# Quantisation scales of VectorE split over two places of neighbouring pair steps, and pair dots one pair later, in a recurrent layer kernel

**Profiler page.** How to read it: one execution, slowest core, us unless ns; L and a number is a source line. 1 busy time by engine, 2 the same in 40 slices (tenths; PEclk the granted TensorE clock), 3 DMA queues, 4 the chain that set the end, 5 groups by cost and what they waited for, 6 DMA issues and landing times.

```text
span 489.9 us, 6240 instructions
## 1 busy us (share of the span) xinstructions
PE 386.6 (79%) x1377; PEld 234.2 (48%) x1377; DVE 440.6 (90%) x1689; ACT 278.2 (57%) x571; POOL 359.1 (73%) x290
## 2 busy tenths in 40 slices
PE   6879788878897797885957998789778487585966
PEld 2244236354543354562444646464555164264845
DVE  5889999999994997949999999899997999999994
ACT  4376993885698258854595368554654235243411
POOL 3643529929779949798699967897798859967742
PEclk9988998969985998899888995789758655675795
DMA  5233835331942096068404841183405610301143
GB/s 126 35 74 87 172 61 127 69 63 34 210 86 48 6 227 118 1 145 179 81 16 105 186 107 24 44 181 89 86 1 136 134 23 0 87 22 21 45 107 86
DMA packets 158250, 42.20 MB, mean 86 GB/s; under 512 B 141379, under 2 KB 156163, under 8 KB 158214
## 3 DMA queue, kind: packets, MB, share of 16 engines
q1 hardware_dynamic: 156390, 41.36, 40.0%
q10 hardware_dynamic: 1824, 0.46, 0.4%
HBM read 22.40 MB, written 19.14 MB: 85 GB/s over the span
## 4 chain that ended last, share of the span: by engine, by line
DVE 36%; PE 25%; POOL 14%; ACT 13%; issue 6%; DMA 4%; ACTq 1%; SPq 0%; POOLq 0%; DVEq 0%
DVE R L1523 7%; PE PJ L2003 6%; DVE S L1712 4%; DVE MP L1687 4%; POOL PQ L653 4%; DVE D_B L1702 4%; DVE D_B L1694 4%; PE PJ L2015 3%; DVE VP L1631 3%; DVE D_B L1638 3%; POOL ZR L728 2%; PE GATE_B L2041 2%; DVE S L1723 2%; PE T_B L2065 2%; DVE HID L1482 1%
## 5 line engine op out<-in xcount | busy, mean ns | idle before, releaser
L2003 PE MATMUL PJ<-XC,w_tap 128*128 128x512 f32 x184 | 91.4, 642 | 5.4 <-ACT XC L958 3.3
L653 POOL TENSOR_TENSOR PQ<-S,Q 128x2048 f32<-128x2048 f32 (+5 forms) x26 | 72.8, 2830 | 1.7 <-DVE S L1723 1.7
L1687 DVE TENSOR_TENSOR MP<-S,K_B 128x256 f32<-128x256 f32 x128 | 53.6, 419 | 8.1 <-ACT K_B L1101 4.8
L2003 PEld LDWEIGHTS PJ<-XC,w_tap 128*128 128x128 f32 x184 | 37.1, 206 | 49.5 <-issue 44.5
L1712 DVE SCALAR_TENSOR_TENSOR S<-S,GA,D_B 128x64 f32<-128x64 f32 x256 | 59.4, 274 | 0.3
L1631 DVE TENSOR_TENSOR VP<-LB,D_B 128x48 f32<-128x48 f32 x256 | 58.0, 227 | 0.7 <-DMA LB<-z_scratch 0.6
L1702 DVE TENSOR_TENSOR D_B<-K_B,DT 128x256 f32<-128x256 f32 x128 | 54.1, 423 | 1.2
L1694 DVE TENSOR_REDUCE D_B<-MP 128x32 f32<-128x256 f32 x128 | 53.5, 418 | 0.3
L1638 DVE TENSOR_REDUCE D_B<-VP 128x16 f32<-128x48 f32 x256 | 51.7, 202 | 0.1
L1523 DVE TENSOR_REDUCE R<-PQ 128x256 f32<-128x2048 f32 (+3 forms) x16 | 35.4, 2218 | 7.2 <-POOL PQ L653 7.2
L2098 PE MATMUL UP_B<-w_gu,XQT 128*128 128x352 f32 x60 | 26.1, 518 | 18.7 <-DVE HID L1482 18.4
(11 more groups left out here) (273 smaller groups left out, 992.3 us busy)
## 6 DMA issues: line engine op xcount, KB each, us to landing
z_scratch<-ZR SPq DMA_DIRECT2D x8, 768.0 KB, 4.6
LB<-z_scratch SPq DMA_DIRECT2D x8, 768.0 KB, 6.5
OC<-reads_scratch SPq DMA_DIRECT2D x16, 256.0 KB, 3.3
qk_scratch<-ZQ SPq DMA_DIRECT2D x7, 512.0 KB, 3.8
LB<-qk_scratch SPq DMA_DIRECT2D x7, 512.0 KB, 4.3
v_scratch<-ZV SPq DMA_DIRECT2D x8, 256.0 KB, 3.3
LB<-v_scratch SPq DMA_DIRECT2D x8, 256.0 KB, 3.4
reads_scratch<-VH SPq DMA_DIRECT2D x8, 256.0 KB, 3.3
```

What stands on the lines that cost most here:

```text
L653: g.tensor_tensor(PQ[x][:, m0:m1, :, 0:HD].rearrange("q m (h j) i -> q (m h) j i", j=HD), S[:, slot:slot + n].rearrange("q m h j i -> q (m ...
L1687: v.tensor_tensor(MP[:, :, :, :, :], bcast(S[:, slot], 1, 2), bcast(keys[:, 0:2, :].rearrange("q x (h i) -> q x h i", i=HD), 3, HD), MUL). ...
L2003: ins = mm(o, w_tap[:, (TAP_OF if c else TAP_OF0)[u], j, :], XC[:, :, j:j + CT], start=(j == 0), stop=(j == TAPS - 1))
```

**Old kernel.**

| | before |
|---|---|
| median of 3 runs | 491.12 us (489.3 to 492.65) |
| profiled execution | 491.67 us, span 489.9 us |
| granted TensorE clock, mean | 0.815 |
| busy: VectorE / TensorE | 440.6 us (90%) / 386.6 us (79%) |
| busy: GpSimd / ScalarE | 359.1 us (73%) / 278.2 us (57%) |
| chain that ended last, by engine | DVE 36%, PE 25%, POOL 14%, ACT 13%, issue 6% |

**Reference program.**

```python
# recurrent branch, per step t; 16 heads of 8x8 state, and a vector of 64 pairs
vp   = einsum('bpi,pij->bpj', vec.reshape(b, D // 2, 2), W_block)
x1, x2 = vp[..., 0], vp[..., 1]
rot  = stack([x1 * ca - x2 * sa, x1 * sa + x2 * ca], axis=-1).reshape(b, D)
vec_new = u * rot + r * c
pred  = einsum('bhij,bhi->bhj', St, kt)
delta = vt - pred
S_new = at * St + bt * (kt[..., :, None] * delta[..., None, :])
read  = einsum('bhij,bhi->bhj', S_new, qt)
...
s = (concatenate([rmsnorm(reads), rmsnorm(vec_states)], -1) @ W_out + b_out) * sigmoid(og_in)

# feed-forward branch
def fp4_quant_dequant(x):                      # blocks of 16
    scale = maximum(max(abs(xb), axis=-1, keepdims=True) / 6.0, 1e-12)
    xn = xb / scale
    return _GRID[searchsorted(_MID, abs(xn))] * sign(xn) * scale
h = silu(fp4_linear(xn, w_gate)) * fp4_linear(xn, w_up)
out = hidden + s * silu(fp4_linear(h, w_down))
```

**Change tried.** In bodies 3 to 6 `x_scale(nxt)` and `h_scale(ch)` are each replaced by three parts: the block maxima, the two scales, and the reciprocal. The maxima go to `q[:, 0, :]` in SBUF and no longer to the PSUM bank `D_B`. A second place for such work, `end_fill`, is added behind the last sum of a pair step. The parts for x stand there in pairs 0, 1 and 2; those for h in pair 7 (end), pair 8 (middle) and pair 8 (end). `pair_dots` moves from the middle of pair 5 to the middle of pair 6, and `ln_inverse` from the middle of pair 10 to its end. Arithmetic, shapes and the number of instructions stay as they are, and so do bodies 0 to 2 and 7.

```diff
--- before.py
+++ after.py
@@ -1460,6 +1460,47 @@
                 dve.wait_ge(ds, base + 3)
                 v.reciprocal(q[:, 3, :], q[:, 2, :]).then_inc(ds, 1)
 
+            def block_most(src, q, ds):
+
+                v.tensor_reduce(q[:, 0, :], src.rearrange("q (n b) -> q n b", b=QB), AX.X, ALU.max,
+                                apply_absolute_value=True).then_inc(ds, 1)
+
+            def block_scales(q, ds, base):
+
+                dve.wait_ge(ds, base + 1)
+                v.tensor_scalar(q[:, 2, :], q[:, 0, :], (1.0 + 2.0 ** -22) / 6.0, 1e-12 * (1.0 + 2.0 ** -22), MUL, ALU.max)\
+                    .then_inc(ds, 1)
+                v.tensor_scalar(q[:, 1, :], q[:, 0, :], 1.0 / 6.0, 1e-12, MUL, ALU.max).then_inc(ds, 1)
+
+            def block_inverse(q, ds, base):
+
+                dve.wait_ge(ds, base + 3)
+                v.reciprocal(q[:, 3, :], q[:, 2, :]).then_inc(ds, 1)
+
+            def x_part(ch, part):
+
+                c, p = num(ch), ch[1]
+                if part == 0:
+                    dve.wait_ge(s["xn_ready"], NG * c + NG)
+                    dve.wait_ge(s["qxp"], 4 * c)
+                    block_most(XN[p][:, :, :].rearrange("q g d -> q (g d)"), xq_s, s["qxd"])
+                elif part == 1:
+                    block_scales(xq_s, s["qxd"], 4 * c)
+                else:
+                    block_inverse(xq_s, s["qxd"], 4 * c)
+
+            def h_part(ch, part):
+
+                c = num(ch)
+                if part == 0:
+                    dve.wait_ge(s["hmul"], NG * c + NG)
+                    dve.wait_ge(s["qhp"], 4 * c)
+                    block_most(HID[ch[1]][:, :], h_s, s["qhd"])
+                elif part == 1:
+                    block_scales(h_s, s["qhd"], 4 * c)
+                else:
+                    block_inverse(h_s, s["qhd"], 4 * c)
+
             def x_scale(ch):
                 c, p = num(ch), ch[1]
                 dve.wait_ge(s["xn_ready"], NG * c + NG)
@@ -1725,6 +1766,8 @@
                 if places.get(5, (0, 0))[1] and (places[5][0] + 1) % VSLOTS == 0:
                     vec_out(ch, places[5][0])
                 vec(6)
+                if 3 <= c < NC - 1:
+                    end_fill(ch, m)
                 if 3 * LAGS.get(c, 0) > NM and m in (LAGS[c], LAGS[c] + 1):
                     extra = places[6][0] + 1
                     vec_step(ch, extra, 0)
@@ -1884,7 +1927,6 @@
                 elif m == 1:
                     h_mul(ch, 0)
                 elif m == 2:
-                    x_scale(nxt)
                     reads_reduce(prv, 1)
                 elif m == 3:
                     h_mul(ch, 1)
@@ -1892,21 +1934,32 @@
                     reads_reduce(prv, 0)
                 elif m == 5:
                     h_mul(ch, 2)
+                elif m == 6:
                     pair_dots(nxt)
                 elif m == 7:
                     h_mul(ch, 3)
                 elif m == 8:
-                    h_scale(ch)
+                    h_part(ch, 1)
                 elif m == 10:
                     vec_inv(prv2)
-                    if has(c, 3):
-                        ln_inverse(nxt3)
                 elif m == 12:
                     reads_inv(prv)
                 elif m == 14:
                     final_sum(prv2)
                 elif m == 15 and c == NC - 2:
                     h_mul(nxt, 0)
+
+            def end_fill(ch, m):
+
+                c, nxt, nxt3 = num(ch), move(ch, 1), move(ch, 3)
+                if m in (0, 1, 2):
+                    x_part(nxt, m)
+                elif m == 7:
+                    h_part(ch, 0)
+                elif m == 8:
+                    h_part(ch, 2)
+                elif m == 10 and has(c, 3):
+                    ln_inverse(nxt3)
 
             def last_fill(ch, m):
 
```

**Estimate beforehand.** A loop of waits through VectorE, GpSimd, ScalarE and TensorE was taken to bound the kernel. 1.3 + 2.5 + 2.5 - 0.3 (saved behind the last looped R) = +6.0 us on 491.1; predicted 497.0 us, range 491.5 to 500.5.

**Outcome.** The edit cost 2.1% of the run time.

The changed kernel took 501.0 us (499.99 to 502.44, four runs) against 490.73 us for the kernel before: 10.3 us more, a ratio of 1.021 with a 95% interval of 1.016 to 1.025. A later comparison gave 499.7 against 488.97 us, a ratio of 1.022 (1.016 to 1.027). The profiled execution took 500.42 us with a span of 498.6 us, 8.7 us longer than the span before. The three turns of the loop between the `R` of body 3 and that of body 6 are 9.9 us longer (219.39 to 389.54 us, against 219.73 to 379.95), and the rest of the span is 1.2 us shorter, so the loss lies in these turns.

The account below looks back on a forecast made before the run.

Parts of the forecast that it names:

- The loop sets the pace: Bodies the change touches: a loop of waits, one turn per body of 53.74 us, sets the pace; VectorE is busy but waits.
- The saving itself: VectorE's issue gaps: a filler hides 0.1 to 0.15 us, six or seven places a body, about 1.1 us a body, 4.5 in all.
- About 2.5 us more between `R` and the pair dots: Between R and BC: dots one pair later, 2.46 us less 0.1, plus 0.15 for the reciprocal of x behind R.
- the last body has room for its share: Seventh body's later dots feed a last body that has slack, so no lengthening is counted there.
- How much of it each turn keeps: Turn starting in the fourth body lengthens by 1.3 us, those starting in the fifth and sixth by the full 2.5 each.
- 1.1 us of slack: Fourth body: the chain passed another way with about 1.1 us of slack, so only 1.3 us is counted there.
- The maxima in SBUF priced at nothing: Block maxima moved to SBUF: cost taken as nothing in the sum.
- a `tensor_scalar` slowed by GpSimd: VectorE with GpSimd beside it: any such slowing would mostly fall into VectorE's waits.

**Why the prediction was right in direction and too small.**

**The main cause.** The change made the kernel 10.3 us slower (501.0 against 490.73 us). The larger part is the pair dots' start one pair step later: moved alone, they made the unchanged kernel 2.0% slower (interval 1.2 to 2.8%; medians 496.5 against 488.68 us). The second part is the maxima's place in SBUF: with the pair dots put back and all else of the change kept, the kernel was still 1.3% slower (0.5 to 2.0%; medians 493.37 against 488.68 us). With the pair dots back and the maxima of x in PSUM, the split alone was within 0.4% of before (0.0 to 0.8%; 489.28 against 488.68 us). With the dots late and the maxima of x in PSUM, in two sessions, the kernel was 7.7 and 7.0 us above before, which again leaves the larger part to the dots. How the whole divides is known only roughly: by the medians the parts, 7.8 and 4.7 us, add up to more than the 10.3 us, and by the loop's three turns, 4.7 and 3.2 us, to less than the 9.9.

**The loop sets the pace: right.** The prediction said that VectorE, though 90% busy, waits for a loop through GpSimd, ScalarE and TensorE, and that work saved on it ahead of the reduction `R` only lengthens a wait. With both costly parts undone, VectorE's busy time was 3.4 us shorter (437.2 against 440.6 us), its waits for GpSimd's product ahead of `R` were 11.6 us in place of 7.2, and the time was no better than before. The saving itself was put a little high: six or seven places at 0.1 to 0.15 us are 0.6 to 1.05 us a body, not 1.1, and the busy time fell by 0.85 us a body.

**About 2.5 us more between `R` and the pair dots: right.** The distance grew from 12.6 to 14.9 or 15.0 us in bodies 3 to 6 of nearly every kernel that has the later dots (15.34 once), and was 12.7 in the changed ones that have not. It was also right that the last body has room for its share: from the `R` of body 6 to that of body 7 the kernel before took 58.51 us and the one with the later dots alone 58.49.

**How much of it each turn keeps: near in sum, wrong turn by turn.** Forecast were 1.3, 2.5 and 2.5 us for three turns, 6.3 in all, with 1.1 us of slack in the first. With the dots moved alone the turns grew by 2.93, 0.72 and 1.08 us, 4.7 in all. The forecast took the chain's way as fixed. Behind the dots the loop has two branches of nearly the same length, one over TensorE's output projection and rotations, one over the rounding of `h` on ScalarE and GpSimd. In the kernel before, the chain took the second in the first turn and the first in the other two; with the dots moved alone it was the reverse. This went with TensorE's clock. The same matmuls of the output projection in the first turn, kernel before and then the one with the dots moved alone:

```profile
251.35 1.12 PE L2168 MATMUL UP_B<-bout_row,ones_row 1*128 1x512 f32 x2
```

```profile
252.41 2.07 PE L2169 MATMUL UP_B<-bout_row,ones_row 1*128 1x512 f32 x2
```

The granted clock there was 1.00 (2.4 GHz) before and 0.50 (1.2 GHz) with the dots moved; in the other two turns it was 0.51 and 0.50 before and 1.00 with the dots moved. These matmuls and the twelve behind them took 2.6 us at the upper level and 4.9 us at the lower. In the eight profiles, the stretch from the dots to the next `R`, less the 1.07 to 1.40 us of the stall told below where there was one, took 39.3 to 39.9 us in the 11 turns in which they ran at the upper level and 40.1 to 41.7 us in the 13 others. So the growth of a single turn mixes the dots' delay with up to some 2 us that go with the clock, and the 1.1 us of slack cannot be judged by it. The sum of three turns was steadier: 160.2 and 160.1 us in the two profiles with neither cost, 164.7 to 166.2 us in the three with the dots late and the maxima of x in PSUM. What sets the clock there was not tried. The medians grew by 7.8 us, 3 us more than the turns; the profile of the kernel before is of an execution of 491.67 us, above its later median of 488.68, so the turns may show too little.

**The maxima in SBUF priced at nothing: the step that failed.** The prediction allowed for a `tensor_scalar` slowed by GpSimd, but let it fall into VectorE's waits. It is not slowed but held, until the GpSimd instruction that is running ends: the first `tensor_scalar` of the x scales took 3.58 us in body 5 in place of 0.18, and ended at 331.39 us where GpSimd's product ends at 331.36. That product is the very one that `R` waits for. In place of a wait directly ahead of `R`, which ends with the product, there is now a wait half a pair step earlier, which ends with the product too, and 1.07 to 1.40 us of VectorE's work come after it. A wait absorbs only what stands before the release; the stall moved work behind it. With the maxima of x in PSUM and the dots still late, the median fell by 3.7 us (499.7 to 496.01 us, on one chip) and three turns by 4.7 us. Had this term been in the sum, it would have been 6.0 + 1.07 + 1.07 + 1.40 = 9.5 us, against 10.3 measured. That it comes so near is in part luck: by the turns the later dots alone cost 4.7 us, not 6.3, and the stall beside them 4.7 to 5.5 us, not 3.5. The rest of that, 2.0 and 1.2 us, went with the clock: the two profiles with the stall have two and one more turns at the lower level than the ones without it.

**It could have been read from the profile before.** In the setup of the unchanged kernel a `tensor_scalar` from SBUF to SBUF shows the same thing. VectorE, then GpSimd, kernel before:

```profile
26.14 1.26 DVE L1512 TENSOR_SCALAR YN<-YA 128x512 f32<-128x512 f32 x1 [3.27 <-ACT YA L996]
```

```profile
24.57 2.55 POOL L777 TENSOR_TENSOR PQ<-PQ 128x1120 f32<-128x1120 f32 x1
```

GpSimd ends at 27.12 us, VectorE 0.28 us later, after 1.26 us. The later profiles bear this out on the same instruction. In seven of the eight it began behind GpSimd's, took 1.26 to 2.62 us and ended 0.28 or 0.29 us behind it. In the eighth, the changed kernel's second profile, it began 0.01 us ahead (24.77 against 24.78 us), took 0.43 us, and GpSimd's instruction took 2.83 us in place of 2.55: the one that began second was held.

The Trainium skill, page "VectorE: DVE Perf Modes", section "Mode 2×_2P — use both read ports for one tensor", says that the mode that needs VectorE's second port asks for operands in SBUF, since PSUM offers one read port. By that rule a maximum in PSUM keeps the instruction clear of GpSimd, and the traces agree: with them in PSUM the first `tensor_scalar` took 181 to 183 ns in the same place, in bodies 4 to 6 with the same product running beside it.

**The scales of h add little.** Their first `tensor_scalar` was held too, 0.82 to 0.85 us in three bodies, by GpSimd's difference `YA`, and took 0.20 us in the one body that has no such instruction. With the dots put back, GpSimd is through with `YA` by then, and all four took 0.20 us. With the dots late, the kernel whose h maxima lay in SBUF and whose x maxima lay in PSUM took 496.42 us, and the one with unsplit scales and both in PSUM 496.5 us on the same chip.

**What to carry to other kernels.**

Before work is moved off or within an engine that is mostly busy, follow the chain once round its loop: here what was added between a release and the next hand-over (the 2.3 us ahead of the pair dots, the 1.07 to 1.40 us behind the stall) lengthened the turns, and what was saved ahead of a wait (3.4 us of VectorE's busy time) bought nothing. A producer of a small result that another engine waits for, such as the 0.68 us of pair dots, was worth more early than the holes filled. Compare sums of several turns: a single one varied by up to 2 us with TensorE's clock. And look at where a small temporary lies: in this kernel a maximum of 32 elements in SBUF tied VectorE to the end of a 4.5 us GpSimd instruction, and the profile booked it as busy time.

**What the runs showed of the hardware.**

- A VectorE `tensor_scalar` on 32 elements a partition with source and destination in SBUF ended within 0.1 us of the running GpSimd instruction's end, up to 3.58 us after its start; one on 512 ended 0.28 us behind it. It is recorded as busy and no releaser is named. VectorE's busy time of 447.2 us in the changed kernel against 440.6 before comes from this: with the dots back and the maxima of x in PSUM no `tensor_scalar` of the scales was held, and it was 437.2 us.
- A reciprocal and a reduction with source and destination in SBUF were not held. In the changed kernel the reciprocal of body 3 ran while GpSimd's products (214.82 us, 9.15 us long) were under way, and the maxima's reduction took 0.68 us at 324.57 us beside a GpSimd instruction that ran to 325.53:

```profile
222.76 0.34 DVE L1478 RECIPROCAL xq_s<-xq_s 128x32 f32<-128x32 f32 x1
```

- The same matmuls ran at either level of TensorE's clock, and a pause ahead of them was not enough to tell which. The 16 that sum the reads' squares, in body 3, kernel before and then the changed one:

```profile
243.83 2.11 PE L2065 MATMUL T_B<-RS,ident 128*128 128x64 f32 x16 [0.62 <-ACT v_s L1172]
```

```profile
244.84 3.65 PE L2118 MATMUL T_B<-RS,ident 128*128 128x64 f32 x16 [3.47 <-ACT v_s L1172]
```

  The granted clock was 1.00 in the first row and 0.50 in the second, behind pauses of 0.62 and 3.47 us. In the eight profiles, the 13 such rows behind a pause of 3.1 to 3.5 us all took 3.26 to 3.65 us; of the 13 behind one of 0.45 to 1.90 us, five took 2.11 to 2.50 us and eight 3.53 to 3.65 us.
